# Relation layer: three of five node blocks placed behind the last gather instead of two

### Which function is being tuned?

```python
for r in range(R):                                   # 4 relations
    mask = edge_type == r
    rel_t = _lrelu(rel_in @ W_R[r] + b_R[r])         # rel_in: source and destination features of each edge
    Q = rel_t @ W_Q[r] + b_Q[r]
    K = rel_t @ W_K[r] + b_K[r]
    V = rel_t @ W_V[r] + b_V[r]
    e = _lrelu(jnp.concatenate([Q, K], axis=1) @ a_w + a_b)[:, 0]
    ...                                              # softmax over the edges of one node and one relation
    h = h + jax.ops.segment_sum(V * attn[:, None], tgt, num_segments=num_nodes)
return jax.nn.elu(h)
...
x = _layernorm(x + _L0_gnn_ref(...), axis=-1)
```

### What does the change do?

One more lower bound on the turn at which a block may begin its join: blocks 2, 3 and 4 (counted from 0) not before turn 105, which is Q + 1, two turns behind the last step of gathers.

```diff
                 steps, at = {}, -1
                 for g in range(NG):
-                    at = max(at + 1, CH * ((reached(g, early) - 1) // CH + 1) + 10)
+                    at = max(at + 1, CH * ((reached(g, early) - 1) // CH + 1) + 10, Q + 1 if g >= NG // 2 else 0)
                     for part in range(3):
                         steps[at + part] = (g, part)
                     at = max(at + 3, reached(g, early) + AHEAD + 1)
                     for part in range(3, PARTS):
                         steps[at + part - 3] = (g, part)
                     at += PARTS - 4
```

### What does the profiler show before the change?

The page is one execution under the profiler, slowest core; times in us unless marked ns, Lnnn a source line. Parts: engine busy times, 40 slices in busy tenths (PEclk is TensorE's granted clock), DMA queues, the critical chain, the costliest instruction groups (busy, mean ns, idle before and its releaser), DMA issues. The chain is left out here.

```text
span 3357.9 us, 39377 instructions
## 1 busy us (share of the span) xinstructions
PE 2111.6 (63%) x9903; PEld 1702.8 (51%) x9903; DVE 1613.8 (48%) x4408; ACT 1174.9 (35%) x3337; POOL 1670.3 (50%) x1704
## 2 busy tenths in 40 slices
PE   5235686867774778788872066666667655455467
PEld 2134565756563667676661055555555433233357
DVE  4235676765851124333241054556667653444356
ACT  2244454554520223233331044444444322222234
POOL 3455554555203566556624635555545656666600
PEclk9555555555555889899996555555556776665579
DMA  6543333333202222232313333333332222222255
GB/s 234 201 136 114 113 103 106 103 113 102 62 9 59 67 68 68 79 81 67 82 49 95 102 92 111 109 113 106 107 94 65 68 64 73 67 72 68 65 184 172
DMA packets 244607, 322.35 MB, mean 96 GB/s; under 512 B 105346, under 2 KB 160931, under 8 KB 243045
## 3 DMA queue, kind: packets, MB, share of 16 engines
q0 software_dynamic: 66560, 163.90, 17.0%
q1 hardware_dynamic: 177797, 155.67, 15.2%
HBM read 257.60 MB, written 63.38 MB: 96 GB/s over the span
## 5 line engine op out<-in xcount | busy, mean ns | idle before, releaser
L1311 POOL DMA_INDIRECT e_gathered<-msg_src_table,src_idx x416 | 399.4, 960 | 437.0 <-POOLq L364 175.6
L692 POOL DMA_INDIRECT e_gathered<-rel_src_table,rel_idx x416 | 415.9, 1000 | 402.1 <-ACT e_gathered L891 214.4
L1859 POOL DMA_INDIRECT e_kv<-kv_table,src_idx x416 | 404.5, 972 | 377.7 <-DVE e_weighted L2229 176.0
L1872 POOL DMA_INDIRECT rows_by_src<-e_kv,e_row x416 | 424.8, 1021 | 273.2 <-DVE e_kv L2158 127.9
L1946 PE MATMUL e_ps_q<-e_window,e_spread 64*128 64x128 f32 x1664 | 344.9, 372 | 233.6 <-issue 99.1
L1946 PEld LDWEIGHTS e_ps_q<-e_window,e_spread 64*128 64x128 f32 x1664 | 301.0, 270 | 304.6 <-issue 293.7
L2081 ACT ACTIVATE e_spread<-e_offsets,e_minus_lane 64x512 f32<-64x512 f32 x208 | 149.1, 717 | 668.8 <-remote 444.7
L763 PE MATMUL e_ps_a<-e_typed,e_rel 128*128 128x72 f32 x832 | 203.0, 424 | 173.0 <-DVE e_typed L1007 125.3
L750 PE MATMUL e_ps_r<-e_window,e_spread 64*128 64x128 f32 x832 | 213.3, 432 | 145.7 <-DMA e_window<-rel_dst_table 61.7
L1981 PE MATMUL e_ps_a<-e_onehot,e_weighted 128*128 128x66 f32 x832 | 187.7, 398 | 156.7 <-DVE e_weighted L2229 92.6
L763 PEld LDWEIGHTS e_ps_a<-e_typed,e_rel 128*128 128x128 f32 x832 | 182.9, 324 | 198.5 <-DVE e_typed L1007 134.9
(11 more groups left out here) (445 smaller groups left out, 4292.3 us busy)
## 6 DMA issues: line engine op xcount, KB each, us to landing
n_rows<-rows_by_src SPq DMA_DIRECT2D x26, 1032.0 KB
e_offsets<-group_offsets SPq DMA_DIRECT2D x208, 128.0 KB
e_keys<-tile_keys SPq DMA_DIRECT2D x104, 128.0 KB
e_window<-rel_dst_table SPq DMA_DIRECT2D x416, 32.0 KB
e_mixed<-in_edge_attr_dram SPq DMA_DIRECT2D x103, 128.0 KB
rel_src_table<-t_up SPq DMA_DIRECT2D x5, 2560.0 KB
e_gathered<-rel_src_table,rel_idx POOLq DMA_INDIRECT x416
e_gathered<-msg_src_table,src_idx POOLq DMA_INDIRECT x416
```

The source lines that it names most:

```text
L692: pool.indirect_dma_start(gathered[:, q % GS, j, :], None, rel_table, bass.IndirectOffsetOnAxis(ap=rel_idx[:, q * J + j:q * J + j + 1], ax ...
L1311: pool.indirect_dma_start(gathered[:, q % GS, j, :], None, msg_table, bass.IndirectOffsetOnAxis(ap=src_idx[:, q * J + j:q * J + j + 1], ax ...
L1859: pool.indirect_dma_start(kv[:, q % RING, j, :], None, kv_table, bass.IndirectOffsetOnAxis(ap=src_idx[:, q * J + j:q * J + j + 1], axis=0) ...
L1872: pool.indirect_dma_start(in_order, bass.IndirectOffsetOnAxis(ap=row[:, q // 2 % RS, q % 2 * J + j:q % 2 * J + j + 1], axis=0), kv[:, slot ...
```

### What were the times without the change?

| | us |
|---|---|
| median of 3 runs | 3353.9 (3349.17 to 3367.71) |
| the profiled execution | 3360.01 |
| its span | 3357.9 |
| first and last gather of this layer start | 106.6, 880.6 |
| last node table of this layer stored from | 1049.1 |
| first gather of the next layer | 1057.2 |
| one turn's joins apart, gathers running, nothing beside them (869.54 to 873.57) | 4.0 |
| one edge turn near the end, no gather, nothing beside it (998.67 to 1001.00) | 2.3 |
| VectorE's softmax work of one chunk, from 738.17 to 741.42 and from 748.82 to 756.34 | 10.8 |

### Did it help?

The edit hardly moved the run time (+0.41%).

Over 42 runs of each kernel the median went from 3356.0 to 3370.1 us. The ratio is 1.0041, with a 95% interval of 1.0028 to 1.0053: about 14 us slower (9 to 18). The ratio is taken over fast runs, which leaves out one run of the changed kernel, at 4284.2 us. The forecast was 3361 us and "within 0.5%"; the sign and the place of the loss were forecast, half of its size was.

What follows compares the result with a forecast made beforehand. The prediction took the in-order work of TensorE, VectorE and ScalarE, not GpSimd, to bound the layer while gathers run. Minus 47 beside the gathers, plus 32 and plus 22 behind gave plus 7 us: 3361 us, range 3340 to 3381.

Steps and rivals of the forecast that it cites:

- within 0.5%: Whole kernel: the measured time stays within 0.5% of the kernel before, given a chance of 0.67.
- The work is moved, not removed, and what was overlapped is partly laid bare.: Whole layer: minus 47 plus 54, or plus 7 us, as work overlapped with edge turns is partly exposed at the end.
- In-order work sets the pace, so a block taken out gives back nearly its whole price, 39 us for the block and 8 for the next one's join.: Gather stretch: TensorE, VectorE and ScalarE bound it, so losing block 2 and block 3's join gives minus 47 us.
- The 31 us for a block's parts behind the join: Block 3 after the gathers: 45 us from scaling to norm's end, less six edge turns of 2.3 us.
- 8 us for the join: Price of a block: about 8 us for its join, added to the 31 us of its other parts.
- The edge turns behind the gathers gain 32 us, the bare end 22.: Edge turns take block 2 and most of block 3, plus 32 us; after the last edge sum, plus 22 us.
- The way to the faster side: Turns 76 to 104: six slots keep gathers flowing, so they shrink by 65 us, not 47; time near 3343 us.
- The way to the slower side: Gather stretch: the gathers' own pace or arrival limits what is given back to some 25 us; time near 3383 us.
- How fast gathered rows arrive: Gather stretch: arrival, named beside the gathers' own pace, may limit what is given back to some 25 us.

### Why was the prediction right, and where its terms were wrong?

In this part a turn is one step of the layer's program list. Turns 76 to 104 are the last 28 with gathers, turns 104 to 125 hold only edge sums beside the node blocks, and what follows up to the next layer is the bare end. Blocks count from 0, so block 2 is the third.

**What decided the time.** The change moves the third of five node blocks, and with it the later two, from beside the gathers to behind them. Behind the gathers the layer got 41.8 us longer (152.1 to 193.9 us from turn 104 to the next layer), the same within 1 us in a second pair of kernels, with four slots for gathered rows instead of six. Beside the gathers it got 31 us shorter in the pair of profiled runs and 18 to 31 over four traces in which these turns hold no block. The net of 11 to 24 us brackets the measured 14 us (9 to 18, over 42 runs of each).

**Main cause.** A block is TensorE work plus a chain of small VectorE and ScalarE steps during which TensorE waits. The work stayed the same: TensorE was busy 256.9 us before and 256.5 after over the three stretches. The waits are in part filled by edge work beside gathers or edge sums, and lie bare at the end: TensorE's idle time behind the last edge sum went from 20.7 to 33.6 us, and only 3.3 of these 12.9 us were saved beside the edge sums. With the third block left out, the kernel was 21 us faster than before, its price beside the gathers, and 35 us faster than the changed one, which has that block and the late start of the last two behind them. With two more blocks moved behind, they took 44.5 and 45.8 us at the end, of which 30 each were TensorE's work, and the kernel was 68 us slower (51 to 85) than with three behind.

**"The work is moved, not removed, and what was overlapped is partly laid bare."** Right, in sign and in mechanism: +7 us were forecast, +14 measured.

**"In-order work sets the pace, so a block taken out gives back nearly its whole price, 39 us for the block and 8 for the next one's join."** The first half is not shown. With four slots for gathered rows instead of six the kernel was not slower (0.25% faster, 0.04 to 0.45), so the depth of the gathers' queue does not set the pace; but with no block left in turns 76 to 104, TensorE still stood still 61.9 of 183 us and VectorE 52, so the work of these engines alone does not set it either. The second half was wrong, and this is the step that failed in size. Leaving block 2 out altogether gave 22 us back, moving only block 3's join away 5.5. The 31 us for a block's parts behind the join were what was left of 45 us beside edge sums after taking off six turns at 2.3 us, and to these I added 8 us for the join. From the kernel in which only blocks 3 and 4 start late to the changed one, block 2 with its join cost 32.5 us behind the gathers, not 39; that the join was counted in full, though TensorE goes on with edges beside it, is the likely reason and was not tested by itself. And a price read beside edge sums is not one beside gathers: there a turn took 7.7 us (214.2 over 28) rather than 2.3, and TensorE stood still 2.2 us in each (61.0 over 28) against 1.4 (28.4 over 21) beside edge sums. That a block's chain hides in this standing still fits the 22 us but is argued, not shown.

**"The edge turns behind the gathers gain 32 us, the bare end 22."** They gained 9.6 and 32.2, so 41.8 rather than 54. I took block 3's sums as done when the last edge sum is. TensorE's order puts 8.8 us of them behind it; that moved 9 us from one term to the other and changed nothing in their sum. The rest of the miss, some 12 us, would fit the joins counted in full; no run prices them alone.

**The two errors had opposite signs and partly cancelled.** The price of a block was too high in what comes back (47 for 18 to 31) and in what is paid (54 for 42), so +7 came out near +14. That was luck: the range held for that reason and not because the terms were good.

**The way to the faster side**, gathers flowing so well that 65 us come back, did not happen in any trace. **The way to the slower side**, some 25 us coming back because the gathers' own pace or their arrival limits it, did happen as to the amount, 18 to 22 us in three of four traces; its cause was not shown. Its time of 3383 rested on the same 54 us; with the measured 42 it gives 3373, next to the measured 3370. The two kernels with more blocks behind speak for it too: 42 and 68 us slower than with three behind, where a block that gives back its whole price would have made it 8 and 16.

**Open.** What fills turns 76 to 104 is not settled. VectorE waits there for its join with a release that the profile can't name ("remote"), 24.7 us in the kernel before, 28.0 in the changed one, 24.7 in the kernel before with four slots, 22.2 with block 2 left out and 38.8 with all five blocks behind. Taking blocks away does not clearly shorten it, and behind the last gather there is no such wait. How fast gathered rows arrive is the rival that no run here tested.

### What carries over to other kernels?

Before moving work out of a stretch that looks overloaded, price it in two parts: busy time of the engine that is shared, which moves with it, and the waits of its chain, which cost nothing where other work fills them and everything at the end of a stage. Leaving the piece out altogether prices it in place better than a window does; here 22 us against 39 added up from rows. When two kernels differ by half a per cent, cut both traces at the same step of the program and compare idle time stretch by stretch; whole spans had the wrong sign here. Then ask how far such a stretch varies between traces of the same program: here the gather stretch varied by 13 us, as much as the whole effect, and only the 42 runs gave the sign.

### What I had not expected of the hardware

- The same instructions, in the same order, took 183.2, 195.1 and 196.2 us in turns 76 to 104 of three kernels (191.9 in one that has four slots and ran on the other chip). Ahead of turn 76 it is the same: from the first edge sum to there, the kernel before, the changed one, the one without block 2 and the one with only blocks 3 and 4 late, all with one program up to that point, took 422.4, 409.9, 413.6 and 416.8 us. The stretches without gathers repeated within 0.3 us between the kernels with six and with four slots, on two chips. The chips themselves differ: the kernel before had a median of 3355.0 us on one and 3317.4 on the other.
- Some of the standing still beside the gathers strikes two engines at once. In the changed kernel, from the timeline:

```profile
759.60 1.78 PEld L750 LDWEIGHTS e_ps_r<-e_window,e_spread 64*128 64x128 f32 x8 [0.22 <-issue]
...
765.54 0.26 ACT L884 ACTIVATE e_onehot<-e_distance 128x72 f32<-128x72 f32 x1 [5.96 <-remote]
765.64 0.69 DVE L990 TENSOR_TENSOR e_rel<-e_gathered,e_ps_r 128x512 f32<-128x512 f32 x1 [10.19 <-remote]
```

ScalarE and VectorE resume 0.1 us apart, though ScalarE's instruction reads no gathered row. The same happens at 782.8 and 783.0, at 801.3 and 801.5, and at 849.6 and 849.7. The cause isn't shown.
- No row shows when gathered rows arrive. In the kernel before, the first four gathers were issued from 106.6 us on and the first join that needs them started at 118.2, but it also needed this expansion by TensorE, which ended at 118.1:

```profile
116.03 2.07 PE L750 MATMUL e_ps_r<-e_window,e_spread 64*128 64x128 f32 x8 [22.27 <-ACT e_spread L873]
```

The Trainium skill says (Perfetto Trace Analysis, "Summary: the profiler window per engine type") that for DMA issued by GpSimd the reported time ends with the making of descriptors, and the movement is hidden. No run here tests that; by it, the 1 us of a gather in the profile says nothing of its arrival.
- The Trainium skill says (Perfetto Trace Analysis, "Optimization Strategy") that gaps which repeat can mean too few buffers for the next tile. Here they repeat, and two slots fewer made the kernel no slower, so for this buffer the runs do not bear it out.
